# Graph convolution with layer norm on one core: engine loops over turns of two or four pairs, scatter one pair further back, residual in PSUM

## Chip, cores and metric

One core of one Trainium2 chip. The metric is the device time of one execution in microseconds (us), lower is better. The kernel is written at the level of engine programs: each engine has its own instruction stream, and semaphores order them.

## What is computed

A graph has 1,250 nodes with 128 features and 20,000 edges, sorted by destination. Each edge has 50 attributes and a weight (a length). Four dense layers with gelu turn the attributes into a filter W of 128 features, scaled by a cosine cutoff; messages are the source node's projected features times W; they are summed by destination; two node layers, a residual and a layer norm follow.

```python
C = 0.5 * (jnp.cos(edge_length * (PI / CUTOFF)) + 1.0)
C = C * ((edge_length <= CUTOFF) & (edge_length >= 0.0)).astype(x.dtype)
h = gelu_gt2(edge_attr @ f_w0 + f_b0)
h = gelu_gt2(h @ f_w1 + f_b1)
h = gelu_gt2(h @ f_w2 + f_b2)
h = gelu_gt2(h @ f_w3 + f_b3)
W = h * C[:, None]
xf = x @ lin1_w
msg = xf[src] * W
agg = jax.ops.segment_sum(msg, dst, num_segments=N)
out = agg @ lin2_w + lin2_b
out = gelu_gt2(out) @ lin_w + lin_b
...
x = _layernorm(x + out, axis=-1)
```

All is float32. A float32 product on the tensor engine runs as two passes, so the profile shows two matmuls and two weight loads for each call.

## The kernel before

Edges are cut into 40 groups of 512 (four tiles of 128; the last group has 32), taken two at a time as 20 pairs. An even group uses the even PSUM bank of each stage, an odd group the odd one. Stages of a pair k and who runs them:

- Layer 1 (L385, PE; gelu L311, ACT) reads attributes that SP has loaded (L216, four slots) after layer 1 of four pairs before. Layers 2 (L419) and 3 (L430) keep features on partitions; each has its gelu on ACT (L311).
- Layer 4 (L439, PE) turns the edges onto partitions, four tiles a group. DVE adds its bias (L556, out to `pre4`), ACT takes the gelu (L309), DVE multiplies with the gathered rows into `message` (L570).
- POOL gathers the rows of `xf_dram` by source, one indirect DMA per tile of 128 rows (L285), into eight group slots. It may gather group g when the message of group g - 8 is made (`message_done`). Groups 0 and 1 don't wait for `xf_dram`: their rows of x are gathered raw (L272), turned on PE (L402), copied by ACT (L346) and multiplied with lin1 on PE (L409).
- DVE builds a one-hot of destinations in a window of 64 nodes, `hit` (L538), and weighs it with the cutoff, `onehot` (L542). The scatter (L393, PE) is message times onehot, eight passes a group, into `ps_agg`, which has two banks. DVE then adds that bank into `aggT` at the group's first node (`add_window`, L532); it first loads the column from SBUF into a register (L530). A scatter waits until its message is made and until the window of the group two before has been added (`agg_added`), since that frees its bank.

The order on the engines is written out by hand, unrolled over the 20 pairs, inside one loop over passes (one pass with these inputs). PE, pair k: layer 2; then for the even and the odd group scatter of pair k - 1 and layer 3 of pair k; layer 1 of k + 1; layer 4 of k. ACT: gelus of layers 2 and 3 of k, of layer 1 of k + 1, of layer 4 of k. DVE: hit and onehot of k, windows of k - 1, bias of k (both groups), messages of k (both groups).

Behind the pairs come the nodes, in three chunks of 4, 4 and 2 tiles of 128 nodes: lin2 (L452, PE), gelu (L311, ACT), lin (L457, PE), residual add from `x_plus_b` = x + bias (L585, DVE), statistics (L589, L592), square root on ACT (L354), reciprocal (L596), normalisation per tile (L598, DVE), store by SP (L255, L256).

## Time and profile before

| | us |
|---|---|
| median of 3 runs (lowest to highest) | 302.67 (301.7 to 308.46) |
| the profiled execution | 305.77 |
| its span, from the first to the last instruction | 303.9 |
| busy in it: PE, DVE, ACT, POOL | 210.1, 104.9, 109.5, 157.6 |

The clock granted to PE in the profiled execution was 0.82 of full speed on average. The rows that the prediction uses stand in a section of their own below. In them a line is a group of instructions or, in a timeline, one or a few neighbours: the start, the time they took, the engine, the line of the kernel, the operation, output and inputs, shapes and count; in square brackets the idle time of the engine before it and what ended that. "issue" is a releaser that the profile doesn't show, "remote" a semaphore whose post fits no instruction or transfer on this core.

### The profile page before, as it was taken

Reading aid. Unit: us, or ns where it says so; the run is one execution under the profiler, and the core shown is the slowest. Engines: PE = TensorE matmul, PEld = TensorE weight load, DVE = VectorE, ACT = ScalarE, POOL = GpSimd, SP = SyncE. Lnnn points to the kernel's source line nnn. Section 1 sums busy time; section 2 is a strip of 40 time slices with the busy share of each in tenths; the row PEclk is TensorE's granted clock in tenths of the full one; section 3 lists DMA queues with packets and bytes.
Section 4 is the critical chain, followed back from the end, with each engine's and each line's share of the span. In section 5 each row is a group of like instructions: output and inputs, shape, how many; then the busy total and the mean of one; then the engine's idle time right before and its main releaser. Section 6 shows DMA issues by size and latency. Waiting matters only on the chain.

```text
span 303.9 us, 3156 instructions
## 1 busy us (share of the span) xinstructions
PE 210.1 (69%) x948; PEld 135.1 (44%) x948; DVE 104.9 (35%) x225; ACT 109.5 (36%) x175; POOL 157.6 (52%) x165
## 2 busy tenths in 40 slices
PE   3597206967982797953967972796979259999550
PEld 3335205543642463632643632464555136667340
DVE  4611003142540516504052540514145032555255
ACT  1443002433630454622343620452353044555140
POOL 6677772746676176774746676166657706000000
PEclk9969555879995599995889996597899758999685
DMA  7722110202251020221202211121212111000002
GB/s 207 226 86 79 52 52 20 80 26 79 59 156 55 27 79 28 80 79 29 80 28 81 63 53 52 30 70 39 81 30 66 52 36 43 26 27 27 0 2 84
DMA packets 13027, 18.75 MB, mean 62 GB/s; under 512 B 3462, under 2 KB 7740, under 8 KB 13010
## 3 DMA queue, kind: packets, MB, share of 16 engines
q0 software_dynamic: 5024, 10.25, 11.9%
q1 hardware_dynamic: 7504, 7.82, 8.2%
q10 hardware_dynamic: 482, 0.48, 0.6%
q8 instruction: 8, 0.13, 0.2%
q14 instruction: 9, 0.07, 0.1%
HBM read 17.25 MB, written 1.28 MB: 61 GB/s over the span
## 4 chain that ended last, share of the span: by engine, by line
PE 51%; another core or an unknown queue 18%; issue 17%; DVE 6%; ACT 5%; DVEq 1%; ACTq 1%
PE ps_agg_even L393 7%; PE ps_even L430 6%; PE ps_odd L439 5%; PE ps_agg_odd L393 5%; PE ps_even L439 5%; PE ps_odd L419 5%; PE ps_even L419 5%; PE ps_even L385 4%; PE ps_odd L430 4%; ACT h L311 2%; DVE message L570 2%; DVEq L530 1%; DVE normed L598 1%; PE ps_even L452 1%
## 5 line engine op out<-in xcount | busy, mean ns | idle before, releaser
L285 POOL DMA_INDIRECT gathered<-xf_dram,src_idx x149 | 147.4, 989 | 95.2 <-DVE message L570 51.2
L311 ACT ACTIVATE h<-ps_even,biases_sb 128x512 f32<-128x512 f32 x60 | 40.9, 682 | 50.6 <-PE ps_even L430 22.7
L311 ACT ACTIVATE h<-ps_odd,biases_sb 128x512 f32<-128x512 f32 (+1 forms) x60 | 39.8, 663 | 50.4 <-remote 21.9
L393 PE MATMUL ps_agg_even<-onehot,message 128*128 128x64 f32 x160 | 25.2, 310 | 28.0 <-DVE message L570 21.4
L309 ACT ACTIVATE h<-pre 128x512 f32<-128x512 f32 (+1 forms) x40 | 24.8, 622 | 49.7 <-DVE pre L556 45.5
L393 PEld LDWEIGHTS ps_agg_even<-onehot,message 128*128 128x128 f32 x160 | 24.2, 226 | 41.3 <-DVE message L570 29.8
L439 PE MATMUL ps_odd<-w_mlp_sb,h 128*128 128x128 f32 (+1 forms) x154 | 23.5, 301 | 18.3 <-ACT h L311 18.3
L439 PE MATMUL ps_even<-w_mlp_sb,h 128*128 128x128 f32 x160 | 25.4, 307 | 9.9 <-ACT h L311 9.9
L439 PEld LDWEIGHTS ps_even<-w_mlp_sb,h 128*128 128x128 f32 x160 | 21.3, 207 | 24.5 <-ACT h L311 19.2
L439 PEld LDWEIGHTS ps_odd<-w_mlp_sb,h 128*128 128x128 f32 (+1 forms) x154 | 21.1, 212 | 19.3 <-ACT h L311 19.1
L393 PEld LDWEIGHTS ps_agg_odd<-onehot,message 128*128 128x128 f32 (+1 forms) x154 | 24.5, 226 | 11.3 <-issue 11.2
L556 DVE TENSOR_TENSOR pre<-ps_even,row_biases_sb 128x512 f32<-128x512 f32 x20 | 13.8, 690 | 44.4 <-PE ps_even L439 26.2
L570 DVE TENSOR_TENSOR message<-h,gathered 128x512 f32<-128x512 f32 (+1 forms) x38 | 25.7, 679 | 2.5 <-ACT h L309 1.1
L430 PE MATMUL ps_even<-h,w_mlp_sb 128*128 128x512 f32 x40 | 25.9, 733 | 0.0
L419 PE MATMUL ps_even<-h,w_mlp_sb 128*128 128x512 f32 x40 | 24.2, 691 | 0.8 <-ACT h L311 0.8
L385 PE MATMUL ps_even<-edge_in,w_mlp_sb 50*128 50x512 f32 x40 | 22.7, 647 | 2.8 <-issue 2.8
L532 DVE TENSOR_TENSOR aggT<-aggT,ps_agg_odd 128x64 f32 x20 | 4.4, 222 | 58.3 <-remote 27.7
L556 DVE TENSOR_TENSOR pre<-ps_odd,row_biases_sb 128x512 f32<-128x512 f32 (+1 forms) x20 | 13.4, 670 | 30.9 <-remote 20.2
L393 PE MATMUL ps_agg_odd<-onehot,message 128*128 128x64 f32 (+1 forms) x154 | 23.3, 303 | 0.0
L419 PE MATMUL ps_odd<-h,w_mlp_sb 128*128 128x512 f32 (+1 forms) x40 | 23.1, 663 | 0.0
L430 PE MATMUL ps_odd<-h,w_mlp_sb 128*128 128x512 f32 (+1 forms) x40 | 22.9, 655 | 0.0
L385 PE MATMUL ps_odd<-edge_in,w_mlp_sb 50*128 50x512 f32 (+1 forms) x40 | 22.0, 629 | 0.0
(91 smaller groups left out, 148.2 us busy)
## 6 DMA issues: line engine op xcount, KB each, us to landing
edge_in<-in_edge_attrT SPq DMA_DIRECT2D x47, 100.0 KB
gathered<-xf_dram,src_idx POOLq DMA_INDIRECT x149
x_sb<-in_x_nodes SPq DMA_DIRECT2D x1, 576.0 KB
xf_dram<-xf_sb SPq DMA_DIRECT2D x2, 256.0 KB
out<-normed SPq DMA_DIRECT2D x2, 256.0 KB
lin_xT_sb<-in_lin_xT SPq DMA_DIRECT2D x1, 369.0 KB
lin_xT_sb<-in_lin_xT SPq DMA_DIRECT2D x1, 320.0 KB
w_mlp_sb<-in_w_mlp ACTq DMA_DIRECT2D x1, 256.0 KB
```

The costliest lines, as they stand in the source:

```text
L285: nc.gpsimd.indirect_dma_start(out=gathered[0:rows_of(g), g % GATHER_SLOTS, t, :], out_offset=None, in_=xf_dram[:, :], in_offset=bass.Indi ...
L309: nc.scalar.activation(out_ap, in_ap, GELU).then_inc(done, 1)
L311: nc.scalar.activation(out_ap, in_ap, GELU, bias=biases_sb[:, layer:layer + 1]).then_inc(done, 1)
L385: nc.tensor.matmul(ps1[b][:, 0:n], w0[b], edge_in[rows, k % EDGE_SLOTS, 0:n], start=True, stop=True).then_inc(l1_done, 1)
L393: last = nc.tensor.matmul(ps_agg[b][:, 0:WINDOW], message[0:rows, g % MESSAGE_SLOTS, t, :], onehot[0:rows, (g // 2) % 2, b * TILES_PER_GRO ...
L419: nc.tensor.matmul(ps23[b][:, 0:n], w_mlp_sb[:, 1, :], h1[:, b, 0:n], start=True, stop=True).then_inc(l2_done, 1)
L430: nc.tensor.matmul(ps23[b][:, 0:n], w_mlp_sb[:, 2, :], h2[:, b, 0:n], start=True, stop=True).then_inc(l3_done, 1)
L439: last = nc.tensor.matmul(ps4[b][0:rows, t * FEAT:(t + 1) * FEAT], h3[:, b, t * TILE:t * TILE + rows], w_mlp_sb[:, 3, :], start=True, stop ...
L452: nc.tensor.matmul(node_bank[k][:, 0:n1 - n0], w_node_sb[:, 0, :], aggT[:, n0:n1], start=True, stop=True).then_inc(node2_done, 1)
L532: nc.vector.tensor_tensor(window, window, ps_agg[g % 2][:, 0:WINDOW], ALU.add).then_inc(agg_added, 1)
L556: nc.vector.tensor_tensor(pre4[0:rows, b, 0:tiles, :], ps4[b][0:rows, 0:tiles * FEAT].rearrange("p (t f) -> p t f", f=FEAT), row_biases_sb ...
L570: nc.vector.tensor_tensor(message[0:rows, g % MESSAGE_SLOTS, 0:tiles, :], h4[0:rows, b, 0:tiles, :], rows_of_x, ALU.mult).then_inc(message ...
```

## The change

- Tiles have 125 edges, groups 500, so all 40 groups are whole. Gathers and index columns keep 128 rows.
- PE, ACT and DVE loop. PE and ACT have two pairs written out ahead and then a loop of nine turns of two pairs; DVE has four ahead and a loop of four turns of four pairs; semaphore values and column offsets are worked out from the turn. SP and POOL stay unrolled.
- PE scatters pair p - 2 in turn p, not p - 1. DVE's order in turn p is bias of p, hit and onehot of p - 1, messages of p - 1, windows of p - 2, with both columns loaded before the two waits. `pre4` and `h4` have four slots instead of two.
- Edge attributes have two slots instead of four. Layer 1 of pair 0 and its gelu run before the count of passes is read.
- The residual x and the bias of lin are put into the output's PSUM banks by PE, between the last scatter and lin2 (`ident`, `ones`), and lin accumulates onto them. `x_sb`, `x_plus_b` and `resid` are gone; `w_node` is loaded by ACT early on.
- The chunks of the nodes are 2, 4 and 4 tiles. DVE normalises the first and the third from PSUM, ACT the second (scale and shift). ACT issues the last store.

```diff
-TILE = 128
+TILE = 125
...
-EDGE_SLOTS = 4
...
                     sp.wait_ge(l1_done, r * GROUPS + 2 * k + 2)
-                    load_pair((k + EDGE_SLOTS) % PAIRS)
+                    load_pair((k + 2) % PAIRS)
...
+                def pair(before, p):
+                    for b in range(2):
+                        g = before * 4 + (2 * p + b)
+                        act.wait_ge(l2_done, g + 1)
+                        gelu(h2[:, b, :], ps23[b][:, 0:GROUP], 1, act2_done)
...
+                    for b in range(2):
+                        layer1(before * 4 + (2 * p + 2 + b), b)
+                    for b in range(2):
+                        g, slot = before * 4 + (2 * p + b), (2 * p + b) % 4
+                        act.wait_ge(bias4_done, g + (bias4_credit + 1))
+                        gelu(h4[:, slot, :, :], pre4[:, slot, :, :], None, act4_done)
...
+                with act.Fori(0, PE_TURNS - 1) as j:
+                    before = r * PE_TURNS + j
+                    pair(before, 2)
+                    pair(before, 3)
...
+            root(0)
+            root(1)
+            act.wait_ge(shift_done, 1)
+            c0, c1 = pieces[1]
+            for c in range(c0, c1):
+                last = nc.scalar.activation(normed[:, c, :], out_bank[1][:, (c - c0) * FEAT:(c - c0 + 1) * FEAT],
+                                            ACT.Identity, bias=shift[:, c:c + 1], scale=rstd[:, c:c + 1])
...
+                def scatter(before, p, b):
+                    g, slot = before * 4 + (2 * p + b), (2 * p + b) % 4
+                    pe.wait_ge(message_done, g + (message_credit + 1))
+                    pe.wait_ge(agg_added, g + (agg_credit - 1))
...
+                with pe.Fori(0, PE_TURNS - 1) as j:
+                    before = r * PE_TURNS + j
+                    for p in (2, 3):
+                        layer2(before, p)
+                        scatter(before, p - 2, 0)
+                        layer3(before, p, 0)
+                        scatter(before, p - 2, 1)
+                        layer3(before, p, 1)
+                        next_layer1(before, p)
+                        layer4(before, p)
+                last = r * PE_TURNS + (PE_TURNS - 1)
+                for p in range(2):
+                    for b in range(2):
+                        scatter(last, p, b)
...
+            for k, (c0, c1) in enumerate(pieces):
+                nc.tensor.matmul(out_bank[k][:, 0:(c1 - c0) * FEAT], ones[0:1, :],
+                                 row_lin_b_sb[:, 0:(c1 - c0) * FEAT], start=True, stop=False)
+                for c in range(c0, c1):
+                    nc.tensor.matmul(out_bank[k][:, (c - c0) * FEAT:(c - c0 + 1) * FEAT],
+                                     xT_sb[:, c * ROWS:(c + 1) * ROWS], ident[:, :], start=False, stop=False)
+
             pe.wait_ge(agg_added, passes * GROUPS + agg_credit)
...
+                def add_windows(before, p):
+                    cols = [dve.value_load(base_col[0:1, bass.ds(before * 8 + (2 * p + b), 1)], min_val=0, max_val=NODES)
+                            for b in range(2)]
+                    for b in range(2):
+                        dve.wait_ge(scatter_done, before * 8 + (2 * p + b + 1))
+                        dve.wait_ge(agg_added, before * 8 + (agg_credit + 2 * p + b))
...
+                first = r * DVE_TURNS
+                for p in range(4):
+                    add_bias4(first, p)
+                    if p > 0:
+                        weigh_onehot(first, 0, p - 1)
+                        messages(first, 0, p - 1)
+                    if p > 1:
+                        add_windows(first, p - 2)
+                with dve.Fori(0, DVE_TURNS - 1) as j:
+                    before = r * DVE_TURNS + j
+                    for p in range(4, 8):
+                        add_bias4(before, p)
+                        weigh_onehot(before, j, p - 1)
+                        messages(before, j, p - 1)
+                        add_windows(before, p - 2)
+                last = r * DVE_TURNS + (DVE_TURNS - 1)
+                weigh_onehot(last, DVE_TURNS - 1, 3)
+                add_windows(last, 2)
+                messages(last, DVE_TURNS - 1, 3)
+                add_windows(last, 3)
```

## Rows read from the trace of the kernel before

**Rows 1.** The page, part 4: shares of the chain that ended last, by engine.

```profile
PE 51%; another core or an unknown queue 18%; issue 17%; DVE 6%; ACT 5%; DVEq 1%; ACTq 1%
```

**Rows 2.** Table by stretches: us, then PE, PEld, DVE, ACT, POOL busy, clock, DMA.

```profile
50.90:104.00 53.10, 38.36 (x172) 24.77 (x172) 16.26 (x31) 18.43 (x30) 31.71 (x32) 0.82 0.25 70
...
258.90:267.20 8.30, 8.30 (x46) 5.34 (x45) 4.41 (x8) 5.09 (x9) 0.00 (x0) 1.00 0.10 31
```

**Rows 3.** Timeline, all engines, a clean pair: start us, us, engine, line, operation.

```profile
266.18 1.06 PE L439 MATMUL ps_odd<-w_mlp_sb,h 128*128 128x128 f32 x8
...
267.28 0.69 DVE L556 TENSOR_TENSOR pre<-ps_odd,row_biases_sb 128x512 f32<-128x512 f32 x1 [0.20 <-PE ps_odd L439]
...
267.89 1.47 DVE L570 TENSOR_TENSOR message<-h,gathered 128x512 f32<-128x512 f32 x2
...
268.80 1.00 PE L393 MATMUL ps_agg_even<-onehot,message 128*128 128x64 f32 x8
...
269.27 0.68 DVE L538 TENSOR_TENSOR hit<-dst_rel,iota_f 128x512 f32<-128x512 f32 x1
...
269.99 0.69 DVE L542 TENSOR_TENSOR onehot<-hit,cut 128x512 f32<-128x512 f32 x1
...
274.44 1.06 PE L439 MATMUL ps_odd<-w_mlp_sb,h 128*128 128x128 f32 x8
```

**Rows 4.** Timeline, all engines, a burst of gathers and the next one's start.

```profile
64.44 1.42 POOL L285 DMA_INDIRECT gathered<-xf_dram,src_idx  x1 [3.56 <-DVE message L570]
...
71.12 1.06 PE L439 MATMUL ps_odd<-w_mlp_sb,h 128*128 128x128 f32 x8
...
73.65 0.94 POOL L285 DMA_INDIRECT gathered<-xf_dram,src_idx  x1 [0.30 <-issue]
75.32 0.69 DVE L556 TENSOR_TENSOR pre<-ps_odd,row_biases_sb 128x512 f32<-128x512 f32 x1 [2.83 <-remote]
75.92 1.47 DVE L570 TENSOR_TENSOR message<-h,gathered 128x512 f32<-128x512 f32 x2
...
77.39 1.43 POOL L285 DMA_INDIRECT gathered<-xf_dram,src_idx  x1 [2.80 <-DVE message L570]
...
83.51 0.69 DVE L556 TENSOR_TENSOR pre<-ps_odd,row_biases_sb 128x512 f32<-128x512 f32 x1 [0.20 <-PE ps_odd L439]
```

**Rows 5.** Waits of the whole span: total us, times, longest us.

```profile
POOL gathered L285 <- DVE message L570: 51.2, 12, 7.5
...
DVE pre L556 <- remote: 25.5, 9, 5.3
```

**Rows 6.** Timeline, POOL: first gather of the first and the last released burst.

```profile
50.91 1.23 POOL L285 DMA_INDIRECT gathered<-xf_dram,src_idx  x1 [5.52 <-DVE message L570]
...
250.72 0.94 POOL L285 DMA_INDIRECT gathered<-xf_dram,src_idx  x1 [7.53 <-DVE message L570]
```

**Rows 7.** Timeline, all engines: the last window add, right behind another one.

```profile
286.60 0.22 DVE L532 TENSOR_TENSOR aggT<-aggT,ps_agg_odd 128x64 f32 x1 [0.83 <-DVE aggT L532]
```

**Rows 8.** Timeline, all engines: the first scatter, and layer 4 of pair 1.

```profile
50.18 1.97 PE L393 MATMUL ps_agg_even<-onehot,message 128*128 128x64 f32 x8 [0.97 <-DVE message L570]
...
58.15 1.06 PE L439 MATMUL ps_odd<-w_mlp_sb,h 128*128 128x128 f32 x8
```

**Rows 9.** Timeline, all engines, from the last layer 4 to the norm.

```profile
280.84 0.41 PE L439 MATMUL ps_odd<-w_mlp_sb,h 128*32 128x128 f32 x2
...
284.64 0.69 PE L393 MATMUL ps_agg_odd<-onehot,message 32*128 32x64 f32 x2
...
286.88 2.08 PE L452 MATMUL ps_even<-aggT,w_node_sb 128*128 128x512 f32 x2 [1.55 <-DVE aggT L532]
...
291.91 0.69 DVE L585 TENSOR_TENSOR resid<-x_plus_b,ps_even 128x512 f32<-128x512 f32 x1 [5.08 <-PE ps_even L457]
...
294.49 1.11 DVE L598 TENSOR_SCALAR normed<-resid,mean_var,rstd 128x128 f32<-128x128 f32 x4
```

**Rows 10.** The page, part 3: a queue that carries instructions: packets, MB, share.

```profile
q8 instruction: 8, 0.13, 0.2%
```

450 lines of the change are left out of this document (216 added, 234 removed).

## Prediction

> **What bounds the kernel now.** I read the page first: the chain that ended last gives 18% of the span to "another core or an unknown queue" and 17% to "issue" [rows 1]. One core runs, so the first name can only mean a semaphore whose post came later than the work that it stands for. The table by stretches says where that happens [rows 2]: while POOL gathers, PE is busy 38.36 of 53.10 us and the clock granted is 0.82; in the two clean pairs behind the last gather PE is busy 8.30 of 8.30 us at 1.00. So there are two regimes, and each has its own cycle.
>
> Call X the end of PE's layer 4 of the odd group of a pair. In the clean regime [rows 3] X is 266.18 + 1.06 = 267.24, the next one 274.44 + 1.06 = 275.50: 8.26 us a pair. The path from X is DVE bias odd at X + 0.04, message even at X + 0.65, scatter on PE at X + 1.56 (PE comes out of layer 2 just then), layer 3, layer 1, layer 4. PE is the bound, and the path over DVE is nearly as long.
>
> In the gather regime the burst of eight gathers sets the cycle [rows 4]: it runs 64.44 to 73.65 + 0.94 = 74.59. Layer 4 of the odd group is finished on PE at 71.12 + 1.06 = 72.18, but DVE starts its bias at 75.32, idle 2.83 us on that unnamed releaser, 0.7 us behind the end of the burst. Message and next burst follow at 75.92 and 77.39. Such waits stand nine times before the odd bias, 25.5 us [rows 5]. In the next pair the odd bias starts at 83.51, 6.1 us into the burst of 77.39, released by PE's product itself: nothing is held. So what PE posts about 7 us or more into a burst is held till the burst is over, what it posts before is not. Over all, the 15 intervals from the first released burst (50.91) to the last (250.72) make 13.32 us each [rows 6]. POOL waits 51.2 us in 12 places for messages [rows 5]; the gathers themselves (149 at about 1.25 us) don't change.
>
> **The change, part by part.** The price in each part is for this profiled execution: 303.9 us of span, 305.77 us in all, which is 3.1 above the median of 302.67.
>
> 1. *Window adds move behind the messages.* DVE's order in turn p becomes bias(p), hit and onehot (p-1), messages (p-1), windows (p-2); PE's is layer 2 (p), scatter (p-2), layer 3 (p). This scatter has its messages long ago. But ps_agg has two banks, so scatter(p-2) also waits until windows (p-3) have been added (the wait on agg_added, g + 1), and DVE adds those in turn p-1, as the last thing behind X of pair p-1. Where before onehot and windows lay ahead of the bias, in the shadow of PE's layers, they now lie between X and the scatter. Queued behind PE's wait are layer 3, layer 1, layer 4, and ACT's and DVE's next steps with them. The sum, with durations of [rows 3]: bias odd X + 0.04; hit 0.61 later, X + 0.65; onehot 0.72 later, X + 1.37; message even 0.61 later, X + 1.98; message odd 0.78 later by half of its pair, X + 2.76. The two value loads start when the sequencer has handed that message over; one load before an add costs 0.83 us, the idle time between the last two window adds [rows 7]; two give X + 4.4, the add 0.22, so PE's scatter starts at X + 4.65. It was X + 1.56, and all behind it is as before: 8.26 + 3.1 = 11.35 us for a clean pair. Bounds: loads wholly hidden, 3.45 + 0.22 = X + 3.7, 10.4 us; loads behind both messages, X + 5.3, 12.0 us. I take the middle: the sequencer hands an operation over before it ends (in [rows 3] the next one starts 0.61 us on, under 0.69 us of work), so the loads run under the last message, but only under that one.
>
> 2. *Messages one pair further back.* A burst starts 1.47 us after its message starts (75.92 to 77.39 [rows 4]), so now at X + 1.98 + 1.47 = X + 3.45, where it was 77.39 - 75.28 = 2.1 behind the release (75.28 is the odd bias less 0.04). A burst holds X back until 10.9 us after its own start (75.28 - 64.44 = 10.84 in [rows 4]). In the changed kernel X falls 11.35 - 3.45 = 7.9 us into the burst, on the late side: at 7.7 (72.18) it was held, at 6.1 not. So the cycle is 10.9 + 3.45 = 14.35 us where it is held and 11.35 where it isn't. Against 13.32 that is +1.03 or -1.97 a pair. I take 12 of 15 as held (before, too, some pairs slipped through): 12 x 1.03 - 3 x 1.97 = **+6.4 us**. All held: +15.4. None held: -29.6.
>
> 3. *The first messages.* They ran just ahead of the scatter of 50.18, and ahead of bias(1); now bias(1) comes first. X of pair 1 was 58.15 + 1.06 = 59.21 [rows 8]; without the two scatters before it (1.97, and some 1.5 for the second, which overlaps its neighbours) it is 55.75, and the first released burst starts at 55.75 + 3.45 = 59.2, not 50.91: **+8.3 us**. The raw product before 50.18 stays, since the first 24 gathers, back to back, hold PE's posts as now. Layer 1 ahead of the count of passes saves up to 2 us of start, which that stall swallows. That is no gain and no loss here; if the stall went, it would be 2 us.
>
> 4. *From the last burst to the last X.* Before: 250.72 to 280.84 + 0.41 = 281.25 [rows 6, 9], 30.5 us. The messages that release it now run one pair later, so only three X follow: 10.9 + 2 x 11.35 = 33.6: **+3.1 us**.
>
> 5. *The last two scatters.* Before, from X to the end of the last scatter 285.33 - 281.25 = 4.1 us [rows 9]. Now two pairs are left: scatter even of pair 18 at X + 4.65, odd done at X + 6.3, its windows at X + 7.5, messages of 19 to X + 9.0, scatter to X + 9.9: **+5.8 us**.
>
> 6. *Residual in PSUM, norm split.* Three bias products (1,280 columns, 2.5 of what took 2.08 us at half clock in [rows 9]) and 20 passes of x against the identity (1.06 us for 8) stand on PE ahead of the wait for the sums: 2.6 + 2.7 = 5.3 us at full clock, double at half, where 1.55 us of waiting was (285.33 to 286.88 [rows 9]): +3.8. Behind it, the 17.0 us to the end of the span become some 11.2: the three resid adds go (0.69, about 0.69, half of it: 1.8 us), ACT normalises four of ten chunks (1.11 us of DVE), and the first piece has two chunks and DVE's statistics of the later pieces no longer wait behind a normalisation, so they start 2.7 instead of 5.0 us behind layer 2 (291.91 - 286.88): 5.2 us; some 0.6 for the last store, issued on ACT beside SP's. Together -5.8. Sum **-2.0 us**, between -4 and +4 with the clock.
>
> 7. *500 edges, loops, loads.* Products of 500 for 512 columns save 2% of about half of PE's 8.30 us a pair, 0.1 us, where PE now waits anyway: 0, with the last group now as long as the others (in part 5). With two edge slots a load has a pair's time, and PE asks for it a cycle later: 0; if it were late, it would be late by less than a pair's gap. ACT's two small loads run in the first burst's stall. The fused waits and register steps of dynamic addresses lie under 0.69 us operations; their cover is DVE's engine queue, at most 0.2 us for each of six operations if it goes, within the bounds of part 1.
>
> The returns of the loops: the queues of kind "instruction" moved 8 packets, 0.13 MB, for 0.2% of 16 engines' span, so 9.7 / 8 = 1.2 us each [rows 10]; the trace of before has no taken return, so a return costs 0 to 2.4 us (two such packets). PE has nine, ACT nine, DVE four. I take 0: PE waits 3.1 us a pair for the window anyway and DVE has 5 us between its window and the next bias.
> The Trainium skill (Runtime: NRT & Kernel Launch, Instruction fetch mechanics) says that a jump back to code outside the two pages at hand must fetch them before work goes on, and so prefers unrolled code. By that rule PE could stall at each of its nine returns, by the row above at most 22 us, of which the wait for the window hides most; no run here shows it yet.
>
> **Sum:** 6.4 + 8.3 + 3.1 + 5.8 - 2.0 = +21.6. 305.77 + 21.6 = 327.4, less the 3.1 by which that execution lies above the median: **324 us**, 7% slower.
>
> **Rivals.**
> - *The hold vanishes for this phase* (the other side): X at 7.9 us into a burst is posted in time, since the edge load now comes at another moment against the gathers. For it: the bias of 83.51. Against it: that of 75.32, and nine such waits. It decides from about ten of 15 pairs unheld. The gather regime then gives -29.6, the step to the last X 3 less: 8.3 - 29.6 + 0.1 + 5.8 - 2.0 = -17.4: 285 us. Chance 0.16.
> - *Half and half*: with 8 of 15 unheld, 7 x 1.03 - 8 x 1.97 = -8.5; total +6.7, 309 us. Within 2% lie 9 to 12 unheld. Together 0.21, half of it within 2%.
> - *No window wait* (that part 1 is wrong and the scatter is free): DVE's order would cost nothing, clean pairs stay 8.26, X falls 8.26 - 3.45 = 4.8 into the burst; double bursts as before, 13.3 a pair. The step to the last X is 10.9 + 2 x 8.26 = 27.4, 3.1 less, and the last scatters cost 5.8 - 3.1 = 2.7: 8.3 - 3.1 + 2.7 - 2.0 = +5.9, 309 us. Chance 0.08.
> - *Returns exposed*: each jump back to a loop's start has to wait for two instruction packets, with nothing running meanwhile, and PE's nine fall at other times than its waits for windows: 9 x 2.4 on top, 346 us. Against it: the eight packets of before cost PE no time that I can find. Chance 0.04. This is the rule of the Trainium skill named above, at its full price.
> - *My forecast*, 10 to 15 pairs held: 0.51; 318 to 334 us, to 341 with the half clock in parts 4 and 6 (0.85 us for a pass instead of 0.43).
>
> **How the numbers follow.** Range 292 to 341: it leaves out the unheld case (0.16) and the exposed returns (0.04), and reaches into the mixed case as far as 13 pairs unheld. About 2% is what a measurement of this kernel can tell from no change. Faster by over 2%: 0.16, the unheld case. Within 2%: 0.13, half of the mixed one and part of the case without the window wait. Slower: 0.71, the rest.
>
> **What would show it.** Scatter (the matmul of the one-hot) starting some 4.6 us behind X, with DVE's window add as releaser, and clean pairs of 11.3 us: part 1. Bursts 14.3 apart with the odd bias waiting 2 to 3 us on the unnamed releaser: part 2. First released burst near 59 us: part 3. PE busy about 5 us ahead of layer 2 of the nodes: part 6. Wrong would be: bursts 11 apart or less, no waits on the window, or the unnamed waits gone, as then something other than the gathers held PE's posts.

## The result, and the profile after

| | before | after |
|---|---|---|
| median, us (lowest to highest) | 305.41 (301.32 to 310.48) | 358.27 (353.64 to 361.06) |
| the profiled execution, its span | 305.77, 303.9 | 353.46, 351.6 |
| clock granted to PE, mean | 0.82 | 0.763 |

The ratio is 1.174, 95% interval 1.165 to 1.183: 17% slower, where 7% was forecast and 341 us was the upper end. The span grew by 47.7 us, the forecast was +21.6. Executions more than 1.5% above the fastest of the same kernel are left out wherever a ratio has an interval, and where too few are left there is none.

A clean pair behind the last gather first (timeline, all engines; answers to [rows 3]). X, as in the prediction, is the end of PE's layer 4 of the odd group; here it is 304.59 + 0.71 = 305.30.

```profile
304.59 0.71 PE L395 MATMUL ps_odd<-w_mlp_sb,h 128*125 128x128 f32 x5
...
305.34 0.69 DVE L556 TENSOR_TENSOR pre<-ps_odd,row_b_sb 125x512 f32<-125x512 f32 x1 [0.18 <-PE ps_odd L395]
305.95 0.68 DVE L565 TENSOR_TENSOR hit<-dst_rel,iota_f 125x512 f32 x1
...
306.75 0.69 DVE L567 TENSOR_TENSOR onehot<-hit,cut 125x512 f32<-125x512 f32 x1
...
307.36 1.28 DVE L583 TENSOR_TENSOR message<-h,gathered 125x512 f32<-125x512 f32 x2
308.60 0.22 DVE L593 TENSOR_TENSOR aggT<-aggT,ps_agg_even 128x64 f32 x1
308.87 1.10 PE L408 MATMUL ps_agg_even<-onehot,message 125*128 125x64 f32 x8 [1.89 <-DVE aggT L593]
...
315.31 0.27 PE L395 MATMUL ps_odd<-w_mlp_sb,h 128*125 128x128 f32 x1
```

The scatter starts at X + 3.57, released by DVE's window, and the next X is 315.31 + 0.27 = 315.58: 10.28 us. While POOL gathers it is another thing. A pair there (timeline, all engines, the one behind a held X; answers to [rows 4]):

```profile
101.43 0.69 DVE L556 TENSOR_TENSOR pre<-ps_odd,row_b_sb 125x512 f32<-125x512 f32 x1 [2.88 <-remote]
...
104.92 0.94 POOL L255 DMA_INDIRECT gathered<-xf_dram,src_idx  x1 [3.73 <-DVE message L583]
...
105.20 1.97 PE L408 MATMUL ps_agg_even<-onehot,message 125*128 125x64 f32 x8 [5.30 <-DVE aggT L593]
...
106.96 1.98 PE L386 MATMUL ps_even<-h,w_mlp_sb 128*128 128x500 f32 x2
...
110.34 1.98 PE L386 MATMUL ps_odd<-h,w_mlp_sb 128*128 128x500 f32 x2
...
116.08 1.18 PE L395 MATMUL ps_odd<-w_mlp_sb,h 128*125 128x128 f32 x8
...
117.30 0.69 DVE L556 TENSOR_TENSOR pre<-ps_odd,row_b_sb 125x512 f32<-125x512 f32 x1 [0.29 <-PE ps_odd L395]
```

PE waits 5.30 us, then layer 3 takes 1.98 us instead of 1.06: half clock. From the scatter to the next X the same work takes 117.26 - 105.20 = 12.06 us here and 315.58 - 308.87 = 6.71 in the clean pair, and PE is busy throughout in both (table by stretches, columns as in [rows 2]):

```profile
105.20:117.26 12.06, 12.05 (x41) 8.13 (x42) 0.91 (x2) 2.81 (x5) 7.26 (x8) 0.54 0.20 60
308.87:315.58 6.71, 6.71 (x40) 4.59 (x40) 0.92 (x2) 2.70 (x5) 0.00 (x0) 1.00 0.00 0
```

These 5.35 us are nearly all by which this pair exceeds the clean one. X comes at 117.26, past the end of the burst of 104.92, and nothing is held; but the pair took 117.29 - 101.42 = 15.87 us. The table by stretches (columns as in [rows 2]) shows how two kinds of pair alternate, here from one odd bias to the next, and then the sum over 14 pairs (odd bias of pair 3 to that of pair 17):

```profile
101.42:117.29 15.87, 12.09 (x41) 8.16 (x42) 4.32 (x8) 4.60 (x8) 7.54 (x8) 0.57 0.17 50
117.29:130.71 13.42, 10.05 (x48) 5.58 (x47) 4.32 (x8) 5.38 (x9) 7.54 (x8) 1.00 0.16 49
...
88.10:294.92 206.82, 159.18 (x617) 99.60 (x617) 60.00 (x112) 70.24 (x112) 105.63 (x112) 0.77 0.17 49
```

(The second row has more products than the first, since PE runs layer 2 of the next pair while X is held; the two busy times are not for the same work.) One kind runs at 0.57 of full speed here and isn't held; the seven of it take 15.6 to 16.6 us, 16.15 on average. The other runs at 1.00, X comes 6.7 to 6.9 us into the burst and is held till it is over, seven of 13.3 to 13.4 us. 206.82 / 14 = 14.77 us a pair; the same stretch of the kernel before:

```profile
83.51:267.28 183.77, 136.26 (x617) 86.08 (x616) 62.95 (x114) 71.16 (x113) 103.48 (x105) 0.83 0.19 58
```

183.77 / 14 = 13.13 us. Its mean is made of other parts. In three of those pairs the hold falls on another post of PE: layer 3 of the odd group is finished at 88.72, but ACT starts its gelu at 100.30, POOL gathers from 77.39 to 97.81, two bursts in one, and layer 4 waits (timeline, all engines, the kernel before):

```profile
91.86 0.69 ACT L311 ACTIVATE h<-ps_even,biases_sb 128x512 f32<-128x512 f32 x1 [4.32 <-remote]
...
100.30 0.69 ACT L311 ACTIVATE h<-ps_odd,biases_sb 128x512 f32<-128x512 f32 x1 [7.76 <-remote]
...
101.04 2.08 PE L439 MATMUL ps_odd<-w_mlp_sb,h 128*128 128x128 f32 x8 [6.37 <-ACT h L311]
```

This pair takes 19.65 us, and the pair ahead of it is the one of 8.19 us whose bias at 83.51 was heard in time; their mean is 13.9. The trace of the changed kernel above has no such wait of a gelu behind the first gathers; its second trace (after_again) has one, in a pair of 18.74 us. The "pair time", with the clock in its stretch (the column behind POOL's), is the measure for the experiments.

Waits of the whole span, and the first and last released burst on POOL's timeline (answers to [rows 5, 6]):

```profile
POOL gathered L255 <- DVE message L583: 91.3, 16, 16.6
...
PE ps_agg_even L408 <- DVE aggT L593: 61.2, 18, 6.1
...
DVE pre L556 <- remote: 30.7, 9, 6.4
```

```profile
61.45 0.94 POOL L255 DMA_INDIRECT gathered<-xf_dram,src_idx  x1 [16.60 <-DVE message L583]
...
282.69 0.94 POOL L255 DMA_INDIRECT gathered<-xf_dram,src_idx  x1 [3.75 <-DVE message L583]
```

The end, from the last scatters to lin2 (timeline, all engines; answers to [rows 9]): the products L461 and L464 put bias and residual into PSUM.

```profile
325.74 1.91 PE L408 MATMUL ps_agg_odd<-onehot,message 125*128 125x64 f32 x8
...
327.59 1.22 PE L461 MATMUL ps_odd<-row_lin_b_sb,ones 1*128 1x256 f32 x2
...
329.89 2.07 PE L461 MATMUL ps_even<-row_lin_b_sb,ones 1*128 1x512 f32 x2
331.89 2.08 PE L464 MATMUL ps_even<-ident,lin_xT_sb 128*128 128x128 f32 x8
...
337.76 1.06 PE L472 MATMUL ps_even<-aggT,w_node_sb 128*128 128x256 f32 x2
```

### The profile page after: what moved, and what is told of

The parts are those of the page before. It is cut to its first block, busy times and chain, and to the rows that moved or that the text cites. A ratio compares the mean times of both kernels' runs of the same rounds, so it can differ in the third digit from the quotient of the medians.

```text
span 351.6 us, 3451 instructions
## 1 busy us (share of the span) xinstructions
PE 251.4 (71%) x990; PEld 159.9 (45%) x990; DVE 100.1 (28%) x218; ACT 113.3 (32%) x181; POOL 154.0 (44%) x168
## 3 DMA queue, kind: packets, MB, share of 16 engines
q0 software_dynamic: 5120, 10.50, 10.4%
## 4 chain that ended last, share of the span: by engine, by line
PE 53%; issue 15%; another core or an unknown queue 14%; DVE 10%; DVEq 5%; DMA 2%; ACT 1%; SPq 0%
PE ps_agg_even L408 8%; PE ps_even L395 7%; PE ps_even L371 7%; PE ps_odd L386 7%; PE ps_even L386 7%; PE ps_agg_odd L408 6%; PE ps_odd L395 4%; DVEq L587 4%; DVE hit L565 4%; DVE message L583 3%; DMA lin_xT_sb<-in_lin_xT 2%; DVE aggT L593 1%; PE ps_odd L464 1%; PE ps_odd L461 1%
## 5 line engine op out<-in xcount | busy, mean ns | idle before, releaser
L408 PE MATMUL ps_agg_even<-onehot,message 125*128 125x64 f32 x160 | 30.7, 354 | 63.5 <-DVE aggT L593 61.2
L283 ACT ACTIVATE h<-ps_even,biases_sb 128x500 f32<-128x500 f32 x61 | 41.1, 674 | 87.7 <-PE ps_even L386 66.4
L556 DVE TENSOR_TENSOR pre<-ps_even,row_b_sb 125x512 f32<-125x512 f32 x20 | 13.8, 691 | 178.7 <-PE ps_even L395 144.8
L283 ACT ACTIVATE h<-ps_odd,biases_sb 128x500 f32<-128x500 f32 x61 | 41.0, 672 | 34.9 <-issue 18.2
L408 PEld LDWEIGHTS ps_agg_odd<-onehot,message 125*128 125x128 f32 x160 | 29.8, 263 | 12.5 <-issue 12.5
L371 PE MATMUL ps_odd<-edge_in,w_mlp_sb 50*128 50x500 f32 x42 | 30.6, 817 | 0.0
L371 PE MATMUL ps_even<-edge_in,w_mlp_sb 50*128 50x500 f32 x42 | 30.5, 815 | 0.0
L395 PE MATMUL ps_even<-w_mlp_sb,h 128*125 128x128 f32 x160 | 30.2, 346 | 0.0
L386 PE MATMUL ps_odd<-h,w_mlp_sb 128*128 128x500 f32 x40 | 29.4, 826 | 0.0
L386 PE MATMUL ps_even<-h,w_mlp_sb 128*128 128x500 f32 x40 | 29.3, 824 | 0.0
L408 PE MATMUL ps_agg_odd<-onehot,message 125*128 125x64 f32 x160 | 28.3, 339 | 0.0
L381 PE MATMUL ps_even<-h,w_mlp_sb 128*128 128x500 f32 x40 | 22.8, 656 | 2.1 <-issue 2.1
L556 DVE TENSOR_TENSOR pre<-ps_odd,row_b_sb 125x512 f32<-125x512 f32 x20 | 13.8, 691 | 36.6 <-remote 30.7
L381 PE MATMUL ps_odd<-h,w_mlp_sb 128*128 128x500 f32 x40 | 20.8, 603 | 0.0
```

What stands on the lines that cost most here:

```text
L283: nc.scalar.activation(out_ap, in_ap, GELU, bias=biases_sb[:, layer:layer + 1]).then_inc(done, 1)
L371: nc.tensor.matmul(ps1[b][:, 0:GROUP], w0[b], edge_in[rows, slot, :], start=True, stop=True).then_inc(l1_done, 1)
L381: nc.tensor.matmul(ps23[b][:, 0:GROUP], w_mlp_sb[:, 1, :], h1[:, b, :], start=True, stop=True).then_inc(l2_done, 1)
L386: nc.tensor.matmul(ps23[b][:, 0:GROUP], w_mlp_sb[:, 2, :], h2[:, b, :], start=True, stop=True).then_inc(l3_done, 1)
L395: last = nc.tensor.matmul(ps4[b][0:TILE, t * FEAT:(t + 1) * FEAT], h3[:, b, t * TILE:(t + 1) * TILE], w_mlp_sb[:, 3, :], start=True, stop= ...
L408: last = nc.tensor.matmul(ps_agg[b][:, 0:WINDOW], message[:, slot, t, :], onehot[:, p % 2, b * TILES_PER_GROUP + t, :], start=(t == 0), st ...
```

## The experiments

They ran in several comparisons, each on one chip together with the kernel before, whose median there was 307 to 312.5 us; so between comparisons ratios are to be set side by side, not times. The ratios with intervals in the text differ a little from the quotients of medians here. Pair time and clock are those of the profiled execution, from the odd bias of pair 3 to that of pair 17. Two traces of one kernel differ in them: 14.77 and 14.97 us for the changed kernel, 12.14 and 12.10 us with clocks of 0.88 and 0.92 for before_burst_at_x and its repetition.

| kernel | median, us | median over that of before | pair time, us | clock |
|---|---|---|---|---|
| after_again (the changed kernel) | 359.67 | 1.169 | 14.97 (trace above: 14.77) | 0.75 (0.77) |
| unrolled | 352.75 | 1.147 | 14.72 | 0.77 |
| win_early | 352.72 | 1.129 | 14.67 | 0.76 |
| dve_order | 329.06 | 1.056 | 13.56 | 0.78 |
| keep_clock | 355.18 | 1.137 | 14.88 | 0.94 |
| pool_split | 339.86 | 1.088 | 13.87 | 0.75 |
| clock_split | 316.37 | 1.015 | 12.49 | 1.00 |
| dve_order_split | 315.54 | 1.012 | 13.20 | 0.85 |
| dve_order_at_x | 318.52 | 1.037 | 13.28 | 0.84 |
| early_preload | 355.10 | 1.157 | 15.11 | 0.77 |
| no_gather (one execution) | 318.42 | 1.035 | 12.55 | 0.82 |
| no_edge_loads (one execution) | 354.92 | 1.154 | 14.62 | 0.75 |
| before_late_windows | 319.56 | 1.023 | 13.22 | 0.88 |
| before_pool_split | 297.61 | 0.955 | 12.25 | 0.88 |
| before_burst_at_x | 293.49 | 0.956 | 12.14 | 0.88 |
| at_x_repeated (the same kernel) | 294.37 | 0.953 | 12.10 | 0.92 |
| at_x_fill1 | 299.75 | 0.971 | 12.74 | 0.88 |
| at_x_fill2 | 301.73 | 0.977 | 12.25 | 0.95 |

### DVE's order

```diff
                     for p in range(4, 8):
+                        add_windows(before, p - 2)
                         add_bias4(before, p)
...
-                        add_windows(before, p - 2)
...
+                dve.wait_ge(message_done, last * 8 + (message_credit + 6))
```

The four pairs ahead of the loop are changed in the same way.

> The changed kernel, but DVE adds the windows of pair p - 2 ahead of the bias of pair p in each turn, not behind the messages of pair p - 1. The scatter then finds its PSUM bank free. Theory A (PE's wait for the window costs the time, by its length and by the clock that falls to half behind it): clean cycle 8.3 to 8.6 us in place of 10.3, PE waits next to nothing in front of the scatter, no pair of 15 to 16 us is left in the gather regime, whose mean interval falls from 14.75 to 13.3 us or less; time 358 - 15 x 1.4 - 3 x 2 = 331 us or less. Rival B (the gathers alone set the gather regime, the wait for the window only fills time that they take anyway): the interval stays at 14.5 to 15, only the clean pairs get shorter, time 350 to 354 us.

Measured: median 352.72 us (339.75 to 354.17), quotient 1.129 (no interval) where the changed kernel has 1.169. Pairs of 15 to 16 us stayed, and the clean pair is 9.58 us, not 8.3 to 8.6. The largest wait in front of the scatter has another name now (waits of the whole span):

```profile
PE ps_agg_even L408 <- DVE message L583: 56.7, 19, 5.8
```

A is wrong in its main number. The run showed an error in my step 1: the scatter that stands behind X of pair p on PE is that of pair p - 1, and its message is made behind that same X, after bias, hit and one-hot. The message holds it almost as long as the window does. So the one-hot went back ahead of the bias too:

```diff
+                        add_windows(before, p - 2)
+                        weigh_onehot(before, j, p - 1)
                         add_bias4(before, p)
-                        weigh_onehot(before, j, p - 1)
                         messages(before, j, p - 1)
-                        add_windows(before, p - 2)
...
+                dve.wait_ge(message_done, last * 8 + (message_credit + 6))
```

> The changed kernel with DVE's whole order in a turn put back to that of before: windows of p - 2, hit and one-hot of p - 1, bias of p, messages of p - 1. The run with only the windows moved ahead showed that the scatter behind X (the end of layer 4 of the odd group of pair p) is that of pair p - 1, whose message comes behind bias, hit and one-hot, so it still started at X + 2.85. Theory A (with the one-hot ahead of the bias the message is made at X + 0.65 as before, so PE scatters at X + 1.6): clean cycle 8.3 us; in the gather regime X comes early into every burst or is held to its end, interval 9.7 + 0.3 to 1.2 + 2.1 = 12.1 to 13.3 us; time 358 - 15 x 1.9 - 3 x 2 - 2 = 320 to 330 us. Rival B (the gather regime does not hang on DVE's order): interval 14 to 15, time over 345 us.

Measured: 329.06 us (322.47 to 332.24), pair time 13.56, the last clean pair 8.17 us; scatter 1.46 us behind X (293.25 + 1.04 = 294.29) (timeline, all engines, last pair):

```profile
293.25 1.04 PE L395 MATMUL ps_odd<-w_mlp_sb,h 128*125 128x128 f32 x8
...
294.93 1.28 DVE L583 TENSOR_TENSOR message<-h,gathered 125x512 f32<-125x512 f32 x2
...
295.75 1.14 PE L408 MATMUL ps_agg_even<-onehot,message 125*128 125x64 f32 x8 [1.46 <-DVE message L583]
```

A holds, its pair time a little over the 13.3 of the forecast. The quotient is 1.056 (no interval) instead of 1.169: DVE's order is worth some two thirds of the loss. The window by itself, put late in the kernel before:

```diff
-                    if k > 0:
-                        add_window(2 * k - 2)
-                        add_window(2 * k - 1)
                     for b in range(2):
...
+                    if k > 0:
+                        add_window(2 * k - 2)
+                        add_window(2 * k - 1)
```

> The kernel before with one part of the change alone: DVE adds the windows of pair k - 1 behind the messages of pair k, not ahead of its bias. The one-hot stays ahead of the bias. The scatter of pair k then waits for the windows of pair k - 1: message odd until X + 2.1, one load of a column 0.8, add 0.2, so scatter at X + 3.1 instead of X + 1.56. Theory A (a wait of PE for the window lengthens every pair and lowers the clock): clean cycle 9.8 us in place of 8.26, mean interval of released bursts over 13.32 by 0.5 to 1.4 us, time 312 to 325 us. Rival B (such a wait is swallowed in the gather regime): interval 13.3, time 305 to 308 us.

Measured: 319.56 us against 312.5, +7 us or 2.3% of the medians (no interval), clean pair 9.45 (forecast 9.8), pair time 13.22 against 13.13. A's clean pairs are there; in the gather regime the wait was swallowed nearly whole, as B said, though the pairs are other ones: most take 13.6 us, with X held 9.0 us into the burst, and none takes 8 or 19. In this order the window alone explains little.

### Clock and hold, apart and together

```diff
                         layer2(before, p)
+                        pe.wait_ge(bias4_done, before * 4 + (2 * p + bias4_credit))
+                        for b in (0, 1, 0):
+                            nc.tensor.matmul(ps1[b][:, 0:GROUP], w_mlp_sb[:, 1, :], h1[:, b, :],
+                                             start=True, stop=True)
                         scatter(before, p - 2, 0)
```

> The changed kernel with three products of layer 2 more in each turn, written to a free PSUM bank and never read, put where PE waits for the window (behind the bias of the previous pair, ahead of the scatter of the even group): about 2.6 us of work at full clock in a gap of some 3.5 us. They keep PE busy and do nothing else. Theory A (half of the loss in the gather regime is the clock that falls to 1.2 GHz in PE's wait for the window): the layers behind the scatter run at full clock, the pairs of 15.6 to 16.7 us fall to about 12 to 13, the interval from 14.75 to 13 to 13.8, time 340 to 348 us although PE does 50 us more work. Rival B (the clock falls because of the gathers or on average load, not by the wait): the pairs stay at 16, or get longer by the added work, time 358 to 375 us.

```diff
                     pool.wait_ge(message_done, r * GROUPS + g + 1)
+                    if g % 2 == 1 and g > 8:
+                        pool.wait_ge(l4_done, r * GROUPS + g - 3)
```

> The changed kernel, but POOL waits once more: the four gathers of an odd group wait also for layer 4 of the next pair but one behind the pair whose message freed the slot, so the eight gathers of a pair no longer run back to back while PE works towards X (the end of layer 4 of the odd group); the odd half runs right behind X. Theory A (PE's posts are held only by an uninterrupted burst of more than some 6 to 7 us): no bias waits on the unnamed releaser for 3 us, all intervals of the gather regime become 10.4 to 12 us, time 358 - 15 x 3.5 = 305 us, at most 320. Rival B (what is held depends on the number of gathers outstanding, or is no matter of the burst at all): waits on the unnamed releaser stay, and POOL's later start adds to them; time 358 us or more.

> The changed kernel with both single additions: three products more in PE's wait for the window (alone: clock 0.86, but X 3 to 4.6 us held in every pair, no gain) and POOL's further wait (alone: no holds, but layers at half clock, 13.6 us a pair). Theory A (hold and half clock each hide the gain of removing the other): together the gather regime falls to 10.4 to 12 us a pair, 358 - 15 x 3.5 - 3 = 300 to 310 us. Rival B (13.6 us is another limit, for instance POOL's round of gathers and waits): 335 to 345 us, as with POOL's wait alone.

The table by stretches (columns as in [rows 2]), odd bias of pair 3 to that of pair 17: keep_clock,

```profile
89.34:297.64 208.30, 166.00 (x700) 92.44 (x700) 60.02 (x113) 70.49 (x113) 105.67 (x112) 0.94 0.17 49
```

pool_split (the wait added on POOL),

```profile
81.40:275.54 194.14, 161.32 (x613) 95.20 (x614) 60.03 (x113) 70.23 (x113) 113.82 (x112) 0.75 0.19 52
```

and both edits together (clock_split):

```profile
82.82:257.65 174.83, 156.27 (x700) 87.49 (x700) 60.05 (x112) 70.52 (x113) 113.97 (x112) 1.00 0.21 58
```

keep_clock raised the clock from 0.77 to 0.94, and the ratio is 1.147 (1.129 to 1.165), where the changed kernel has 1.161 (1.149 to 1.173): next to nothing, and the pair time is 14.88. A had asked for 12 us or more. No pair of 16 us is left, but X now comes early enough to be held in every pair, 3.2 to 4.6 us from pair 4 on (timeline, PE and DVE; PE is done with both groups at 159.36, DVE hears of the even one at 161.85):

```profile
157.35 1.14 PE L395 MATMUL ps_even<-w_mlp_sb,h 128*125 128x128 f32 x8
158.32 1.04 PE L395 MATMUL ps_odd<-w_mlp_sb,h 128*125 128x128 f32 x8
161.85 0.69 DVE L560 TENSOR_TENSOR pre<-ps_even,row_b_sb 125x512 f32<-125x512 f32 x1 [10.29 <-remote]
```

pool_split (339.86 us, ratio 1.099, interval 1.085 to 1.114) did away with the hold in twelve of 14 pairs, but 0.75 of full clock stayed: its steady pair is 13.6 us, with layer 3 at 1.8 to 1.98 us. Each lone step leaves the other limit. Together the ratio is 1.015 (1.006 to 1.023): 0.146 less than the changed kernel's 1.161, where the single steps give 0.014 + 0.062 = 0.076. In pair time: 14.77, with the one 14.88, with the other 13.87, with both 12.49. This is the clearest evidence of the study: the changed kernel is bound twice, and a pair is either slow or held. What is left of the hold in clock_split, about 2 us a pair, is why it is 12.5 and not the 10.4 of its pair behind the last gather: its two halves follow each other without a gap, so X falls 9.5 us into a burst again.

With DVE's order of before in place of the added products:

> The changed kernel with DVE's order of before and POOL's further wait (the gathers of an odd group wait for layer 4 of the next pair but one behind the pair that freed the slot). Theory A (two things make the gather regime long, and each hides the other: the hold of PE's posts by an uninterrupted burst, and the half clock behind PE's wait; here both are gone): no bias waits on the unnamed releaser, PE at full clock, the interval is that of POOL, 10.3 to 11.5 us, time 358 - 15 x 3.8 - 10 = 285 to 300 us, below that of before. Rival B (POOL's gaps add to the interval and PE's posts are held all the same): 320 to 335 us.

Measured: 315.54 us, pair time 13.20, clock 0.85; the forecast of 285 to 300 was wrong. DVE hears of the odd group 2.2 to 3.4 us late in eight of the 14 pairs (10.5 to 12.5 us each), and five pairs behind such a hold take 15.7 to 15.8 us. This is not the half clock: in the first of them (78.01 to 93.81) PE is busy only 8.02 of 15.80 us and the granted clock is 0.82. The hold has moved to another post of PE, that of layer 3 to ACT, as in the kernel before: the second half follows the first after 0.7 us, POOL then gathers until 88.85, layer 3 of the odd group is finished at 83.16, ACT starts its gelu at 90.97 (timeline, all engines):

```profile
82.10 1.06 PE L388 MATMUL ps_odd<-h,w_mlp_sb 128*128 128x500 f32 x2
...
90.97 0.68 ACT L285 ACTIVATE h<-ps_odd,biases_sb 128x500 f32<-128x500 f32 x1 [5.01 <-remote]
...
91.70 2.07 PE L397 MATMUL ps_odd<-w_mlp_sb,h 128*125 128x128 f32 x8 [4.55 <-ACT h L285]
```

So theory A's "here both are gone" was wrong for the hold, and rival B had its reason right.

### What holds the posts

no_gather keeps only the gathers up to group 9:

```diff
-                for g in range(RAW_GROUPS, GROUPS):
+                for g in range(RAW_GROUPS, RAW_GROUPS + GATHER_SLOTS):
...
+                        landed = 64
```

The messages of later groups so multiply with rows of earlier ones; its output is another one.

> The changed kernel with gathers for groups 2 to 9 only; the gathers for groups 10 to 39 are left out and the messages multiply with the rows that stand in the slots. Theory A (the gathers hold PE's posts): from pair 2 on no bias waits on the unnamed releaser. PE still waits for DVE's messages and windows, so the clean cycle of 10.3 us holds throughout at the clock that it has in the clean pairs: 18 x 10.3 instead of 253 us, 281 us or so in all. Rival B (the hold comes from something else, for instance the edge loads): the waits stay and cycles of 13 to 16 us with them.

no_edge_loads:

```diff
-                    sp.wait_ge(l1_done, r * GROUPS + 2 * k + 2)
-                    load_pair((k + 2) % PAIRS)
...
-                    layer1(before * 32 + 32 * ((p + 1) // 2 + 1), (p + 1) % 2)
+                    layer1(32, (p + 1) % 2)
```

Its output, too, is another one.

> The changed kernel without SP's edge loads inside the loop: layer 1 of every pair reads the attributes of the first two pairs. Theory A (the gathers alone hold PE's posts): the same pattern, odd biases waiting about 3 us on the unnamed releaser till the burst is over, intervals of 14.5 to 15 us, time 350 to 360 us. Rival B (what is late is the edge load, queued behind the gathers' descriptors, or a load and a burst together): no such waits, intervals of 11 to 13, time 310 to 330 us.

Without gathers not one bias is late from pair 3 on; without edge loads the pattern stays (eight of 14 odd biases 0.6 to 3.1 us late, pair time 14.62). So the gathers are needed for the hold and do it without the loads. Both are single executions, but late and not late are plain in each. But no_gather was not 281 us, it was 318. The table by stretches, seven pairs and then four (columns as in [rows 2]):

```profile
99.17:194.55 95.38, 81.84 (x309) 46.23 (x308) 29.86 (x56) 34.95 (x57) 0.00 (x0) 0.75 0.05 15
230.46:271.72 41.26, 33.56 (x177) 20.76 (x176) 17.05 (x32) 19.96 (x33) 0.00 (x0) 1.00 0.06 19
```

95.38 / 7 = 13.6 us and 41.26 / 4 = 10.3 us for the same instructions, with nothing on POOL: the same loop runs at either clock. Two rows of its timeline, one from each stretch, show the same wait in front of the scatter:

```profile
130.05 1.10 PE L408 MATMUL ps_agg_even<-onehot,message 125*128 125x64 f32 x8 [1.87 <-DVE aggT L590]
...
244.24 1.10 PE L408 MATMUL ps_agg_even<-onehot,message 125*128 125x64 f32 x8 [1.87 <-DVE aggT L590]
```

Behind the first, layer 3 runs at 1.2 GHz, behind the second at 2.4. With the same code and the same wait the slow regime kept itself alive, and so did the fast one; the run changed over once, between pairs 12 and 13, behind one pair of 15.2 us. The Trainium skill (TensorE: Matmul & The Clock Gate, HAM oscillation — how this bites in real kernels) describes a kernel that drops to half clock in each round's wait for a DMA, and advises to order its loop so that more products run ahead of each wait. The rows here agree that the half clock comes with a wait in each round, and show that the wait can be one for DVE. The length of the wait alone doesn't settle it: it is 1.87 us at either level.

### The loops

```diff
-                with pe.Fori(0, PE_TURNS - 1) as j:
+                for j in range(PE_TURNS - 1):
```

and so for ACT and DVE.

> The changed kernel with the loops of PE, ACT and DVE written out as straight code, same order, same semaphores. Theory A (loop returns, register steps and instruction fetches cost nothing on the path, since PE waits for the window and DVE for X at each of them): same as the changed kernel within 1.5%. Rival B (each of PE's nine returns is exposed at up to 2.4 us, and the register steps of DVE's waits lie on the path): 8 to 22 us less.

> The changed kernel itself, on the chip of the experiments, as a scale for them: 358 to 366 us (the kernel before takes 311 to 313 us on this chip, 2% more than in the first comparison).

Measured: 352.75 us (351.17 to 355.68) against 359.67 (355.02 to 362.56), ratios to the kernel before of 1.152 (1.141 to 1.163) and 1.161 (1.149 to 1.173). The intervals overlap; at most some 2%, and the pair time is 14.72 against 14.77 and 14.97. Whether the loops cost a few us elsewhere stays open; nine returns at 2.4 us are excluded in the gather regime. The rule of the Trainium skill named in the prediction (Runtime: NRT & Kernel Launch, Instruction fetch mechanics) is for a jump to code outside the pages at hand. The trace has few such fetches: 2 and 6 packets on the two queues of kind "instruction" for all engines after, 8 and 10 unrolled, so most of the returns fetched nothing, and the rule's case is hardly tested here.

### The end

```diff
...
+                preload(0)
                 scatter(last, 0, 0)
                 scatter(last, 0, 1)
+                preload(1)
+                preload(2)
                 scatter(last, 1, 0)
                 scatter(last, 1, 1)
```

`preload(k)` is the bias and residual of piece k as they stood behind the scatters; the two waits of PE ahead of them move along.

> The changed kernel with the residual and the bias of lin put into PSUM earlier: the first piece ahead of the four scatters of the last two pairs, the other two pieces between those of pair 18 and those of pair 19, where PE waits for DVE's messages and windows. Theory A (the 10.1 us of it behind the last scatter, at half clock, are exposed, 8.6 us more than the wait that stood there; ahead of the last scatters they lie in PE's waits of some 3.5 and 2 us and keep its clock up): 6 to 9 us less, 350 to 353 us. Rival B (the end is set by DVE's last messages and windows and the preload only moves): 358 to 360 us.

Measured: 355.10 us (353.85 to 358.11), ratio 1.156 (1.149 to 1.164) against 1.161, not to be told apart by the times. In the traces, from the last X to lin2: 341.44 - 324.29 = 17.1 us, where the changed kernel has 337.76 - 315.58 = 22.2: 5 us. Less than A's 6 to 9: the second and third piece ran at half clock, and the scatters of pair 19 stood behind them on PE till 337.42.

### When the burst starts

```diff
                     pool.wait_ge(message_done, r * GROUPS + g + 1)
+                    if g % 2 == 1 and g > 8:
+                        pool.wait_ge(l4_done, r * GROUPS + g - 5)
```

> The kernel before with POOL's further wait alone: the gathers of an odd group wait for layer 4 of the pair behind the one whose messages freed the slot. Theory A (the hold costs the kernel before as well, 25.5 us in nine waits; a burst broken in two does not hold X): intervals of 10.3 to 11.5 us in place of 13.32, time 302.7 - 15 x 2.2 = 265 to 280 us. Rival B (POOL, nearly saturated, now starts each half later and the hold returns by another phase): 300 to 315 us.

```diff
                     pool.wait_ge(message_done, r * GROUPS + g + 1)
+                    if g % 2 == 0 and g >= 8:
+                        pool.wait_ge(l4_done, r * GROUPS + g - 4)
```

> The kernel before, POOL's eight gathers of a pair wait for layer 4 of the pair behind the one whose messages freed the slots: the burst starts with X (the end of layer 4 of the odd group) and runs in one piece; it no longer waits for gelu and messages of the same pair, 2.1 us behind X. Theory A (the hold ends with the burst, so a cycle is burst 9.7 to 10.2 plus the release 0.2 to 1.2 behind it): held pairs as now, but 10.5 to 11.3 us each instead of 13.0 and no double bursts: 302.7 x 1.02 - 15 x 2.2 = 270 to 285 us on this chip. Rival B (PE's half clock behind each hold takes over, 13 us or more for PE's work): 300 us or more.

In dve_order_at_x the same lines have `g - 2`, since the messages run one pair further back there.

> The changed kernel with DVE's order of before, and the eight gathers of a pair waiting for the X of the pair behind the one whose messages freed the slots, in one piece. Theory A: interval 10.5 to 11.3 us as in the kernel before with this edit, time 329 - 15 x 2 = 295 to 305 us; what is left against the kernel before with the same edit is the late first burst, the last scatters and the end, 15 to 25 us. Rival B (half clock behind the hold): 320 us or more.

Both kernels got faster by a wait added to POOL. before_pool_split: 297.61 us, ratio 0.948 (0.936 to 0.959), pair time 12.25. before_burst_at_x: 293.49, ratio 0.952 (0.945 to 0.960), pair time 12.14, 1 us a pair less than before; A's forecasts of 265 to 280 and 270 to 285 promised too much. The two can't be told apart. A pair of before_burst_at_x (timeline, POOL and PE): the burst is over at 144.57, X is 146.17, and the next burst starts at 147.02, 0.85 us behind X and not behind the messages that follow it.

```profile
143.62 0.95 POOL L287 DMA_INDIRECT gathered<-xf_dram,src_idx  x1 [0.30 <-issue]
...
145.11 1.06 PE L441 MATMUL ps_odd<-w_mlp_sb,h 128*128 128x128 f32 x8
...
146.80 0.68 DVE L558 TENSOR_TENSOR pre<-ps_odd,row_biases_sb 128x512 f32<-128x512 f32 x1
...
147.02 0.95 POOL L287 DMA_INDIRECT gathered<-xf_dram,src_idx  x1 [2.45 <-issue]
```

dve_order_at_x: 318.52 us, ratio 1.038 (1.028 to 1.048), forecast 295 to 305. Six pairs take 15.7 to 17.8 us, and again not by the clock: from 76.34 to 92.03 PE is busy 8.01 of 15.69 us, and ACT hears of layer 3 of the odd group at 89.19, after 5.02 us on the unnamed releaser. Then the same edit of the kernel before was timed again, alone and with work put into PE's gap:

```diff
+                    if 2 < k < PAIRS - 2:
+                        for b in range(2):
+                            nc.tensor.matmul(ps1[b][:, 0:GROUP], w_mlp_sb[:, 1, :], h1[:, b, :],
+                                             start=True, stop=True)
```

This is at_x_fill2; at_x_fill1 has `range(1)`.

> The kernel before with the burst started at X, in more rounds: 0.95 to 0.955 of the kernel before, interval within 0.94 to 0.965.

> The kernel before with the burst started at X and one product of layer 2 more per pair (pairs 3 to 17, not read, 0.85 us at full clock), without a wait, between layer 2 and the scatter, where PE waits for the message behind a held X. Theory A (a hold sends PE to half clock and the pair behind it takes 13 to 17 us; work in the gap keeps the clock): fewer pairs over 13 us, clock 0.92 to 1.0 in the gather regime, time 280 to 290 us. Rival B (the added work only adds): 15 x 0.85 = 13 us at most more, 295 to 306 us.

> As the run with one product more per pair, with two (1.7 us). Theory A: clock 1.00 in the gather regime, every pair 10.5 to 11.5 us, 275 to 288 us. Rival B: PE's own work becomes the cycle and the added 25 us stand in full or in part: 300 to 318 us.

Measured: 294.37 us (ratio 0.967, 0.958 to 0.975), 299.75 with one product more (0.976, 0.958 to 0.995), 301.73 with two (0.987, 0.979 to 0.996). The gain of the burst started at X is 3 to 5%, in this comparison just short of the range that I had given. The added work only added, rival B. It hardly tests the clock, though: with two products the clock between 86.1 and 255.9 us is 0.95 against 0.92, no more than between two traces of one kernel (0.92 and 0.88). What the traces do show is that the long pairs have another cause: in at_x_fill2 PE is busy 9.89 us of the 17.72 from 220.37 on, and layer 4 waits 7.04 us for a gelu whose input from layer 3 ACT hears of late. Of all versions run, before_burst_at_x has the lowest time, and it beats both kernels; before_pool_split is not to be told apart from it by the ratios.

## Why the prediction was right or wrong

The sign and the two mechanisms (PE waits for DVE's window; the hold goes on) were right, the size was not: step 2 left out the half clock behind the hold. By its steps, in the profiled executions:

| step | forecast | measured | from |
|---|---|---|---|
| 2, fifteen intervals | +6.4 | +21.4 | (282.69 - 61.45) / 15 = 14.75, against 13.32 |
| 3, first released burst | +8.3 | +10.5 | 61.45 - 50.91 |
| 4, last burst to last X | +3.1 | +2.4 | 315.58 - 282.69 = 32.9, against 30.5 |
| 5, last scatters | +5.8 | +8.0 | 327.65 - 315.58 = 12.1, against 4.1 |
| 6, residual, norm | -2.0 | +5.4 | below |
| sum | +21.6 | +47.7 | |

- *Step 1, right in place, wrong in its reasoning.* Scatter at X + 3.57 and clean pairs of 10.3 us: the lower bound, so the loads of the columns lie under the messages. But "this scatter has its messages long ago" is false. On PE it stands behind the X of the pair whose turn makes its message, and win_early showed a clean pair of 9.58 us with the window gone. My sum hid this, as the window came later still.
- *Step 2, the one that failed.* The burst started at X + 3.49 as forecast (101.43 to 104.92), and X was held till 9.9 us into a burst, not 10.9, so a held pair takes 13.4 us and not 14.35. What failed is "11.35 where it isn't" held. The unheld pairs took 15.6 to 16.6 us, since PE had waited 5.30 us behind the hold and ran its layers at half clock, 12.06 us from scatter to X for 6.71; I had priced its layers as in the clean pairs. So the pairs that I counted as gains of 1.97 us were losses of 2.8 us on average, and the held ones cost about what the mean pair did before. Seven of 14 were unheld, where I took three of 15. For the same reason the rival "the hold vanishes" was no rival: pool_split had hardly a hold and still 13.87 us a pair.
- *Step 2, two readings under it.* "What it posts before is not" held doesn't carry over: in pair 2 of the changed kernel X is 67.50, 6.05 us into the burst of 61.45, and the odd bias starts at 71.41, while 6.09 us was in time before. And an X heard in time was no gain in the kernel before either: the pair of 8.19 us ends in the one of 19.65, where the hold falls on layer 3.
- *Clock.* The half clock stood in my text only for parts 4 and 6.
- *Step 3.* Messages to burst 61.45 - 58.02 = 3.43, as forecast; but X of pair 1 came at 58.02, not at 55.75. The absent scatters did give what I took: from the last raw product to X it is 58.02 - 49.62 = 8.4 us, where it was 59.21 - 47.14 = 12.1. But the first gathers held PE's posts longer: ACT copied the second group's raw rows at 48.98, not at 46.49. Why stays open.
- *Step 5.* The same path, but the scatters took 1.97 and 1.91 us, half clock, where I had priced them at full.
- *Step 6.* The products took 337.76 - 327.65 = 10.1 us where 1.55 of waiting was: +8.6, against +3.8; all of them ran at 1.2 GHz (granted clock 0.50), the case that I had as the upper end. From lin2 to the end it is 351.6 - 337.76 = 13.8 instead of 17.0, -3.2 against -5.8.
- *Step 7.* Loads and 500 edges for nothing: the odd bias is never late for an edge load. Loop returns at 0: no price to be seen in the gather regime, a few us elsewhere are open.
- *Range.* Its ends rested on how many pairs are held. The third case, all pairs paying either way, wasn't among the rivals. The sign was no luck, as steps 3 to 6 alone give +15.2; but that step 2 came out as a loss was: at my prices, half of the pairs unheld would have been a gain of 7 us.

## What to carry to other kernels

A work sum made at one clock holds only where the engine keeps its rhythm: when a change adds a wait of 3 to 5 us to every round of the bound engine, price the work behind it at half clock too (here 12.06 us for what takes 6.71). Where two limits alternate, removing one shows next to nothing, so try them in pairs before dropping a theory. A long pair can have either cause, so look at PE's busy time and clock in it before naming one: PE busy 12.09 of 15.87 us at 0.57 is the clock, busy 8.02 of 15.80 us at 0.82 is a hold. And before blaming a resource in a cycle, ask at which moment of the cycle its work starts: one more wait on POOL, in the kernel before, moved the bursts to a better moment and beat both kernels.

## What the hardware showed that I had not expected

- A burst of indirect DMAs delays PE's posts though nothing is amiss on PE, and only with gathers (no_gather none from pair 3 on, no_edge_loads up to 3.1 us). It falls on posts to DVE (3.2 to 4.6 us in keep_clock) and on posts to ACT, where it is longer when two bursts run into one (88.72 to 100.30 in the kernel before). Its cause inside the chip stays open.
- In no_gather one instruction stream ran seven pairs at 13.6 us and four at 10.3 us, with the same wait of 1.87 us ahead of its scatter: the granted clock, 0.75 or 1.00, depended on the past, not on the code.
- Doing more work can cost nothing: keep_clock has three products more in every pair behind the first two, and its ratio of 1.147 is not above the 1.161 without them.
